# Edge counts with a split source one-hot, a table's weights loaded a stage earlier, and more slots for residual inputs, in a fused four-layer graph network

### Which function is being tuned?

```python
# degrees and aggregation, as each block needs them
count = segment_sum(one_hot(edge_type, 3), dst)                # (1250, 3)
inv   = where(count > 0, 1 / maximum(count, 1), 0)
agg   = segment_sum(xw[edge_type, src] * inv[dst, edge_type][:, None], dst)
# end of the first block: residual jobs with a bias
x = x + (concatenate([x, gat_out]) @ Wu + bu)
# relational layer 1: its input has a node-type embedding behind the features
h = concatenate([x, node_emb[node_type]], axis=-1)             # 768 + 128
out = agg(h @ w_rel1) + h @ w_root1 + b1
```

### What does the change do?

Counting: the source one-hot is 625 wide with three columns of ones behind it; which half of the nodes an edge's source lies in is coded as 0.5 in its key, and the key one-hot is 300 wide. Five weight blocks meet two halves of keys, ten matmuls a chunk; the last block has 128 columns and so gives the degrees in partitions 125 to 127. The first matmul into each bank starts it, and the tile loops are written out, with the tile's offset as an immediate. Degrees are 16-bit and reach their layout through a round trip to DRAM. The embedding table's weights, at a fixed address, are loaded in the stage that transposes the first block's last rows. In `split_products` x tiles have four slots and are asked for three tiles ahead; biases have two slots and the next job's is asked for behind its weights.

```diff
-PER_BANK = 3
 BANK = 512
-BANKS = (NT + PER_BANK) // PER_BANK
+BANKS = 4
+LOW = N // 2
+LB = NT // 2
+PLACES = {0: (0, 0), 1: (0, 1), 2: (0, 2), 5: (1, 0), 6: (1, 1), 3: (1, 2), 7: (2, 0), 8: (2, 1), 4: (3, 0), 9: (3, 1)}
 NEG = -1.0e30
 ROUND = 1.5 * 2.0 ** 23
...
         lo_i = sb("lo_i", [1, TILES], I32)
         hi_i = sb("hi_i", [1, TILES], I32)
-        src_col = sb("src_col", [P, CH + HOT - 1], F32)
-        key_col = sb("key_col", [P, CH + HOT - 1], F32)
-        node_iota = sb("node_iota", [P, N], F16)
-        q_iota = sb("q_iota", [P, Q], F16)
-        hot_src = sb("hot_src", [P, HOT, N], F16)
-        hot_key = sb("hot_key", [P, HOT, Q], F16)
+        upper = sb("upper", [CP, 2, P], F32)
+        src_col = sb("src_col", [P, CH + 2 * HOT], F32)
+        key_col = sb("key_col", [P, CH + 2 * HOT], F32)
+        node_iota = sb("node_iota", [P, LOW], F16)
+        q_iota = sb("q_iota", [P, 2, Q], F16)
+        q_base = sb("q_base", [P, Q], F16)
+        hot_src = sb("hot_src", [P, HOT, LOW + 3], F16)
+        hot_key = sb("hot_key", [P, HOT, 2 * Q], F16)
...
             def _(pool):
-                pool.iota(node_iota[:], [[1, N]], base=0, channel_multiplier=0,
+                pool.iota(node_iota[:], [[1, LOW]], base=0, channel_multiplier=0,
                           allow_small_or_imprecise_dtypes=True).then_inc(consts, 1)
-                pool.iota(q_iota[:], [[1, Q]], base=0, channel_multiplier=0,
+                pool.iota(q_base[:], [[1, Q]], base=0, channel_multiplier=0,
                           allow_small_or_imprecise_dtypes=True).then_inc(consts, 1)
+                pool.memset(hot_src[:, :, LOW:], 1.0).then_inc(consts, 1)
...
                 dve.wait_ge(edges_in, 48)
-                dve.wait_ge(consts, 5)
+                dve.wait_ge(consts, 6)
                 step(dve.tensor_copy(edges[:], edges_i[:]))
+                dve.tensor_copy(q_iota[:, 0], q_base[:])
...
                 step(dve.scalar_tensor_tensor(key[:], edges[:, 2], float(J), edges[:, 1], ALU.mult, ALU.add))
                 step(dve.scalar_tensor_tensor(key[:], base[:], float(REL - 1), key[:], ALU.mult, ALU.add))
+                step(dve.scalar_tensor_tensor(key[:], upper[:], 0.5, key[:], ALU.mult, ALU.add))
+                step(dve.scalar_tensor_tensor(edges[:, 0], upper[:], float(-LOW), edges[:, 0], ALU.mult, ALU.add))
...
                 used = dve.alloc_register("dve_used")
                 dve.reg_mov(used, 0)
-                with dve.Fori(0, TILES) as t:
-                    dve.wait_ge(key_shift, t + 1)
-                    lo = dve.value_load(lo_i[0:1, bass.ds(t, 1)], min_val=0, max_val=CH - HOT)
-                    hi = dve.value_load(hi_i[0:1, bass.ds(t, 1)], min_val=1, max_val=CH - 1)
+                for t in range(TILES):
+                    lo = dve.value_load(lo_i[0:1, t:t + 1], min_val=0, max_val=CH - HOT)
+                    hi = dve.value_load(hi_i[0:1, t:t + 1], min_val=HOT, max_val=CH)
                     with dve.Fori(lo, hi + 1, HOT) as c:
-                        g = dve.snap(used, min_val=0, max_val=TILES * CH)
-                        cols_at = [dve.snap(c + u, min_val=u, max_val=CH - 1 + u) for u in range(HOT)]
+                        g = dve.snap(used, min_val=0, max_val=TILES * 2 * CH)
+                        cols_at = [dve.snap(c + u, min_val=u, max_val=CH + HOT + u) for u in range(HOT)]
                         for u in range(HOT):
                             dve.wait_ge(hot_free, g + u + 1)
-                            dve.tensor_scalar(hot_src[:, u], node_iota[:], src_col[:, bass.ds(cols_at[u], 1)], None,
+                            dve.tensor_scalar(hot_src[:, u, :LOW], node_iota[:], src_col[:, bass.ds(cols_at[u], 1)], None,
                                               ALU.is_equal).then_inc(hot_ready, 1)
-                            dve.tensor_scalar(hot_key[:, u], q_iota[:], key_col[:, bass.ds(cols_at[u], 1)], None,
+                            dve.tensor_scalar(hot_key[:, u], q_iota[:].rearrange("p h q -> p (h q)"),
+                                              key_col[:, bass.ds(cols_at[u], 1)], float(-Q * t), ALU.subtract,
                                               ALU.is_equal).then_inc(hot_ready, 1)
                         dve.reg_add(used, used, HOT)
-                    dve.wait_ge(hot_ready, 2 * dve.snap(used, min_val=HOT, max_val=TILES * CH))
-                    dve.tensor_scalar(key_col[:], key_col[:], float(-Q), None, ALU.add).then_inc(key_shift, 1)
             @block.tensor
             def _(pe):
                 pe.sem_inc(hot_free, HOT)
...
                 used = pe.alloc_register("pe_used")
                 pe.reg_mov(used, 0)
-                def count_tile(n, v):
-                    lo = pe.value_load(lo_i[0:1, bass.ds(n, 1)], min_val=0, max_val=CH - HOT)
-                    hi = pe.value_load(hi_i[0:1, bass.ds(n, 1)], min_val=1, max_val=CH - 1)
+                def group(v, first):
+                    g = pe.snap(used, min_val=0, max_val=TILES * 2 * CH)
+                    for u in range(HOT):
+                        pe.wait_ge(hot_ready, 2 * g + 2 * u + 2)
+                        for b in range(LB):
+                            end = LOW + 3 if b == LB - 1 else (b + 1) * P
+                            for h in range(2):
+                                bank, at = PLACES[h * LB + b]
+                                ins = pe.matmul(ps[0:end - b * P, BANKS * v + bank, at * Q:(at + 1) * Q],
+                                                hot_src[:, u, b * P:end], hot_key[:, u, h * Q:(h + 1) * Q],
+                                                start=first and u == 0 and at == 0, stop=False, skip_group_check=True)
+                        ins.then_inc(hot_free, 1)
+                    pe.reg_add(used, used, HOT)
+                def bounds(n):
+                    return (pe.value_load(lo_i[0:1, n:n + 1], min_val=0, max_val=CH - HOT),
+                            pe.value_load(hi_i[0:1, n:n + 1], min_val=HOT, max_val=CH))
+                following = bounds(0)
+                for n in range(TILES):
+                    v = n % 2
+                    lo, hi = following
                     pe.wait_ge(acc_free, n + 1)
-                    for b in range(BANKS):
-                        pe.matmul(ps[0:P, BANKS * v + b, :PER_BANK * Q], k.zeros[0:P, 0:P], k.zeros[0:P, 0:PER_BANK * Q],
-                                  start=True, stop=False, skip_group_check=True)
-                    with pe.Fori(lo, hi + 1, HOT) as c:
-                        g = pe.snap(used, min_val=0, max_val=TILES * CH)
-                        for u in range(HOT):
-                            pe.wait_ge(hot_ready, 2 * g + 2 * u + 2)
-                            for b in range(NT + 1):
-                                hot = hot_src[:, u, b * P:(b + 1) * P] if b < NT else k.ones16[0:P, 0:P]
-                                at = b % PER_BANK * Q
-                                ins = pe.matmul(ps[0:P, BANKS * v + b // PER_BANK, at:at + Q], hot, hot_key[:, u],
-                                                start=False, stop=False, skip_group_check=True)
-                            ins.then_inc(hot_free, 1)
-                        pe.reg_add(used, used, HOT)
-                    for b in range(BANKS):
-                        ins = pe.matmul(ps[0:P, BANKS * v + b, 0:64], k.zeros[0:P, 0:P], k.zeros[0:P, 0:64],
+                    group(v, True)
+                    if n + 1 < TILES:
+                        following = bounds(n + 1)
+                    with pe.Fori(lo + HOT, hi + 1, HOT):
+                        group(v, False)
+                    for bank in range(BANKS):
+                        ins = pe.matmul(ps[0:P, BANKS * v + bank, 0:1], k.zeros[0:P, 0:P], k.zeros[0:P, 0:1],
                                         start=False, stop=True, skip_group_check=True)
                     ins.then_inc(acc_ready, 1)
-                with pe.Fori(0, TILES // 2) as i:
-                    for v in range(2):
-                        count_tile(2 * i + v, v)
-                if TILES % 2:
...
                     act.wait_ge(acc_ready, n + 1)
-                    for b0 in range(0, NT, PER_BANK):
-                        nb = min(PER_BANK, NT - b0)
-                        acc = ps[0:P, BANKS * v + b0 // PER_BANK, :nb * Q].rearrange("p (b r j) -> p b r j", b=nb, j=J)
-                        act.copy(k.counts[:, b0:b0 + nb, :, bass.ds(n * J, J)], acc)
-                    at = NT % PER_BANK * Q
-                    sums = ps[0:P, BANKS * v + NT // PER_BANK, at:at + Q].rearrange("p (r j) -> p r j", j=J)
-                    act.copy(k.degrees[:, :, bass.ds(n * J, J)], sums).then_inc(acc_free, 1)
+                    def part(bank, at, cnt):
+                        return ps[0:P, BANKS * v + bank, at * Q:(at + cnt) * Q].rearrange("p (b r j) -> p b r j", b=cnt, j=J)
+                    cols = bass.ds(n * J, J)
+                    act.copy(k.counts[:, 0:3, :, cols], part(0, 0, 3))
```

(109 more changed lines are left out.)

58 lines of the change are left out of this document (26 added, 32 removed).

### What does the profiler show before the change?

The page is one execution under the profiler, slowest core; times in us unless marked ns, Lnnn a source line. Parts: engine busy times, 40 slices in busy tenths (PEclk is TensorE's granted clock), DMA queues, the critical chain, the costliest instruction groups (busy, mean ns, idle before and its releaser), DMA issues. The chain is left out here.

```text
span 3891.1 us, 55147 instructions
## 1 busy us (share of the span) xinstructions
PE 3285.8 (84%) x21624; PEld 3118.0 (80%) x21625; DVE 1737.9 (45%) x3384; ACT 1154.1 (30%) x2053; POOL 540.9 (14%) x692
## 2 busy tenths in 40 slices
PE   7957588574999478895776979999999999999898
PEld 7847587573998477785676559999999999999898
DVE  6785884844232476765656731222231222311112
ACT  2343232323343333232422522223231222312222
POOL 0001000010210252111321011111112112110110
PEclk9958796787999689997788989999999999999999
DMA  2212200022112222111223222233232222222312
GB/s 69 55 23 39 46 26 9 20 87 89 43 43 59 84 39 51 52 30 57 63 52 90 65 64 65 63 89 88 76 90 68 66 76 65 71 58 57 105 53 69
DMA packets 286606, 235.06 MB, mean 60 GB/s; under 512 B 112842, under 2 KB 272528, under 8 KB 286320
## 3 DMA queue, kind: packets, MB, share of 16 engines
q1 hardware_dynamic: 173370, 165.60, 16.0%
q10 hardware_dynamic: 112950, 65.63, 6.1%
HBM read 197.24 MB, written 33.95 MB: 59 GB/s over the span
## 5 line engine op out<-in xcount | busy, mean ns | idle before, releaser
L3122 PE MATMUL psum<-p_w_hi,h_lo 128*125 128x384 f32 (+1 forms) x1680 | 533.5, 318 | 44.5 <-POOL p_w_lo L2891 31.7
L3123 PE MATMUL psum<-p_w_lo,h_hi 128*125 128x384 f32 (+1 forms) x1680 | 531.2, 316 | 0.0
L3125 PE MATMUL psum<-p_w_hi,h_hi 128*125 128x384 f32 (+1 forms) x1680 | 530.7, 316 | 0.0
L3183 PE MATMUL psum<-p_c_st,p_v_lo 125*128 125x312 f32 (+1 forms) x1800 | 510.2, 309 | 13.9 <-ACT p_c_st L2950 13.9
L2267 PE MATMUL psum<-v,g_e 125*125 125x193 f32 (+4 forms) x2320 | 427.2, 343 | 102.3 <-DVE g_e L2067 102.1
L3183 PE MATMUL psum<-p_c_st,p_v_hi 125*128 125x312 f32 (+1 forms) x1800 | 508.6, 308 | 0.0
L2267 PEld LDWEIGHTS psum<-v,g_e 125*125 125x125 f32 x2320 | 385.4, 202 | 135.3 <-DVE g_e L2067 59.0
L2950 ACT CAST p_c_st<-p_c 125x624 fp32r<-125x624 uint16 (+2 forms) x450 | 285.7, 679 | 393.0 <-DMA p_c<-c_dram 214.4
L3122 PEld LDWEIGHTS psum<-p_w_hi,h_lo 128*125 128x125 f32 x1680 | 316.0, 188 | 50.1 <-POOL p_w_lo L2891 29.3
L3032 DVE TENSOR_TENSOR p_v_lo<-psum,p_v_hi 125x384 fp32r<-125x384 f32 (+1 forms) x210 | 109.1, 520 | 549.3 <-ACT p_v_hi L2966 549.3
L3183 PEld LDWEIGHTS psum<-p_c_st,p_v_lo 125*128 125x128 f32 x1800 | 337.6, 190 | 16.0 <-ACT p_c_st L2950 16.0
(11 more groups left out here) (280 smaller groups left out, 5929.1 us busy)
## 6 DMA issues: line engine op xcount, KB each, us to landing
p_c<-c_dram ACTq DMA_DIRECT2D x45, 761.7 KB
p_w_raw<-in_L_gnn_w_rel_dram SPq DMA_DIRECT2D x96, 192.0 KB
p_c<-c_dram ACTq DMA_DIRECT2D x30, 610.4 KB
p_c<-c_dram ACTq DMA_DIRECT2D x15, 766.6 KB
p_w_raw<-in_L_gnn_W_dram SPq DMA_DIRECT2D x84, 128.0 KB
c_dram<-counts SPq DMA_DIRECT2D x15, 610.4 KB
p_scale<-inv_dram SPq DMA_DIRECT2D x54, 156.0 KB
t_rows<-x_dram SPq DMA_DIRECT2D x20, 375.0 KB
```

What stands on the lines that cost most here:

```text
L3122: pe.matmul(prod, lo[:, b, cols], w_hi[:, slot, :w], start=(b == 0), stop=False)
L3123: pe.matmul(prod, hi[:, b, cols], w_lo[:, slot, :w], start=False, stop=False)
L3125: ins = pe.matmul(prod, hi[:, b, cols], w_hi[:, slot, :w], start=False, stop=end)
L3183: return pe.matmul(ps[:, 2 + u % UB, :n], v[:, b, off:off + size], counts_at[:, :n], start=start, stop=stop, skip_group_check=True)
```

### How fast was the old version?

| what | value |
|---|---|
| median of 3 runs | 3890.21 us (3887.41 to 3918.21) |
| the profiled execution's own time / its span | 3892.95 us / 3891.1 us |
| TensorE matmuls / weight loads busy | 3285.8 us (84%) / 3118.0 us (80%) |
| VectorE / ScalarE / GpSimd busy | 1737.9 / 1154.1 / 540.9 us |
| 15 to 212 us, counting: PE / DVE / ACT busy | 176.71 / 136.60 / 60.06 of 197.00 us |
| matmuls against the ones (one a chunk) | 200 |
| 212 to 251 us, finishing the counts: PE / DVE busy | 13.42 / 29.09 of 39.00 us |
| the same stage: DMA issues of the last counts / each degree pass (L412, L415) / last two mask pieces start / last inverse (L432) starts | 212.61 to 225.55 / 4.06 us / 247.32 us / 250.21 us |
| 787 to 798 us, transposing for the first block's end: PE / DVE busy | 6.53 / 4.15 of 11.00 us |
| 903 to 970 us, transposing for the second block: PE / DVE / ACT busy | 18.86 / 26.82 / 24.19 of 67.00 us |
| the same stage: statistics of its first four row tiles start | 913.30, 916.18, 919.08, 921.99 us |
| 1955 to 2128 us, residual jobs of the third block: PE / DVE busy | 130.65 / 98.76 of 173.00 us |

### Faster or slower?

Faster: a run takes 1.6% less time than it did.

The changed kernel takes 3828.78 us (median of 4 runs, 3827.39 to 3838.59) against 3892.04 us of the kernel before (4 runs, 3887.41 to 3918.21): a ratio of 0.9839, 95% interval 0.9819 to 0.9859, or 63 us less. The forecast was 3831 us, 3808 to 3862. The profiled execution took 3828.04 us, its span is 3826.2 us; TensorE's matmuls are busy for 3257.8 us (85%), its weight loads for 3095.4 us, VectorE for 1708.0 us, ScalarE for 1160.4 us.

The account below looks back on a forecast made before the run. TensorE was taken to pace counting and the matmul stages, and to wait for transfers in the table's transposing stage. Terms: 30 - 4 + 24 - 5 + 14 = 59 us gained, so 3831 us, range 3808 to 3862.

Parts of the forecast that it names:

- Counting: Counting, 25 tiles of eight chunks: shorter gaps and fewer matmuls, less added preparation and branches, a net gain of 30 us.
- the eleventh matmul of each chunk: Counting: ten matmuls instead of eleven take 0.065 us off each of 200 chunks, 13 us.
- the term of 29: Counting, between tiles: of about 2 us on TensorE about 0.85 stays, 1.15 saved a tile, 29 us.
- The 12 us for preparation and branches: Counting: added preparation and branches in longer code give back perhaps 12 us of the gain.
- VectorE's one-hots: Counting, between tiles: TensorE waits for one-hots, which VectorE starts only at 104.64; part of the gap of about 2 us.
- The rival of the forecast: Counting loops written out 25 times stall on new code, 5 us a tile, 125 us: about 3926 us; slower by over 1%, 0.04.
- Finishing the counts: After counting: the round trip of scattered two-byte degrees queues behind count stores, may end after the mask; 4 us lost.
- The table's weights: Transposing stage with the table: TensorE waits 41.7 us; rows then pace it at about 3 us a tile; 24 us gained.
- The early load: First block's transposing stage: issuing the loads outlasts its 11 us and delays the next stage's weights; 5 us lost.
- Residual jobs: Product stage with residual jobs: four x slots and earlier biases cut TensorE's 32.3 us of waits; 14 us gained.
- two tiles of lead: Residual jobs: near 6 us more lead for x tiles hides the short waits and half of the 12.0 us one.

### Why was the prediction right, and in which terms it missed?

The forecast was 59 us, in five terms; measured were 63. The main cause of the gain is TensorE's work in counting: it sets its own pace there, so what was taken from it came off. With counting and finishing put back as before, the changed kernel took 3861.5 us in place of 3828.8, 33 us, over half of the whole.

**Counting: 42 us less 12 for preparation and branches, so 30.** The forecast took 29 us from the gap between two tiles and 13 us from the eleventh matmul of each chunk. From closing to closing of a tile 7.66 us became 6.18 us, over 24 intervals 35.4 us. Eight chunks take 5.38 us in place of 5.75, which is 9 us over 25 tiles and not 13, because a matmul with its weight load now takes 0.067 us and took 0.065. The rest of a tile, its pauses, clears and closings, fell from 1.9 to 0.8 us, which is 28 us: so the term of 29 came as forecast. Put back one at a time, the four bank-clearing matmuls cost 19.0 us and an eleventh matmul a chunk 13.4 us. The remaining 3 us are about what one tile lost before the change, and the forecast did not name the cause: one pause of 1.86 us was followed by a granted clock of 0.66 for 5 us, and that tile took 10.41 us where its neighbours took 7.3. After the change the clock stayed at full speed through counting; that the shorter pauses kept it there is likely and was not tested by itself.

The 12 us for preparation and branches are the term that was mis-sized: the first one-hot starts at 17.64 us against 17.62, and tiles take 6.0 to 6.6 us but for two of 7.0 and a last one of 5.5. What preparation there is did not come on top of the remaining gap, it is that gap: 10.9 us of pauses in mid-tile, mostly 0.3 to 0.5 us each and at most 1.2, while TensorE's sequencer reads the next tile's bounds (16.0 us of pauses between tiles before). The forecast also named VectorE's one-hots as what TensorE waits for between tiles. That step did not hold: the profile gives "issue" as the reason of these pauses before the change, and after it the one-hots that a chunk behind such a pause needed were done 1.6 us before the pause ended. The rival of the forecast, stalls on new code at 5 us a tile, did not come. On the clears, the Trainium skill's "PSUM — Partial Sum Buffer", section "The four PSUM rules", says that the first matmul of an accumulation clears the written-marks of the whole bank it writes into; by that rule one starting matmul serves three accumulations in a bank, and no clearing matmul is needed. The trace agrees as far as it can: the 0.97 us of clears a tile are gone and nothing stands in their place.

**Finishing the counts: 4 us lost to the round trip of the degrees.** The step failed in its reason and was too large. The degrees were back at 208.99 us, and the mask went on until 215.2. From the last closing to the store of the inverses are 43.2 us where there were 40.8, a loss of 2.4 us; 2.1 us of it is, by the rows, the addition of two halves of the degrees (2.11 us) which stands on VectorE ahead of the additions that lead to the mask.

**The table's weights: 24 us gained.** The stage fell from 63.5 to 40.2 us, and with the late load put back it took 62.7. The size held, and the reasoning for the stage's start: TensorE waited 41.7 us but only 23 came off, because the rows arrive 3 us apart and are the next limit. That is so for the first four of them; from 888.6 us on VectorE works without a pause and sets the pace, 3.3 us a row tile at first.

**The early load: 5 us lost to the next stage's weights.** The step failed: the products behind took 109.2 us with the early load, 108.8 before and 109.4 with the load put back late, and the first of them starts 3.6 us into its stage in all three. The 8.63 us of issue for the embeddings were read as their own cost. They were time in a full queue, behind ten row tiles of 375 KB (6.30 us there again with the load put back late); in an empty queue they take 0.97 us, the weights 1.9, and all is issued 3.3 us after the stage began.

**Residual jobs: 14 us gained.** The direction held and the term was too large. The stage fell by 8.0 us (246 to 254 us in five profiles with the new slots, 258 and 262 in two with the old), and with the product stages put back the kernel took 3836.2 us, 7.4 more, which by itself is within noise. What came off were VectorE's waits for biases, 7.8 us, and its shorter waits for x tiles. The forecast gave two tiles of lead, 6 us, off a wait of 12.0 us; that wait became 11.1 us. The forecast took the x tile as the only thing that is late. The wait comes from two scatters of 1,250 single numbers in the same queue, which hold it for some 10 us, most of that time at 1 to 3 GB/s; a third scatter makes the next longest wait, 8.7 us. Everything behind them is late: x tiles, which now have four slots, and result stores, which still have two, so that VectorE's wait of 12.8 us for an x tile became one of 11.7 us for a store. With the three vectors written as runs of ten numbers (their readers left as they were, so for the time alone) TensorE's waits fell from 24.6 to 8.7 us and the stage by 17.4 us. The Trainium skill says in "DMA: Bandwidth & Descriptors", section "Specifications", that a transfer needs at least 512 bytes to run at line rate; the trace agrees, with 2,353 of 2,527 packets under 512 bytes from 1944 to 1953 us while the rate fell from 127 to 1 GB/s.

The misses, against the profiles: 5 us more than forecast came from counting, 2 less were lost in finishing and 5 less to the early load; 1 less came from the table's stage and 6 less from the residual jobs. Together they make 5 to 6 us, the distance from 59 to the 64.9 between the two spans.

### What carries over to other kernels?

Before a slot is added, list all that stands behind the same queue: more slots on one side move the wait to the side that has fewest, here from loads to stores. A long DMA issue in a trace may be the backlog and not the transfer; look at what was issued just ahead before its time is charged to a move. A row that names what a pause waited for names the semaphore that came last; look up when the operand that was needed was done, and what the engine's own sequencer did meanwhile. Where TensorE sets its own pace, each matmul removed is worth its start-to-start time and can be summed, and where it waits for rows, a hidden load brings only the difference to the next limit.

### What did the runs show of the hardware that was not expected?

Two DMAs of 5 KB in single numbers kept the queue from about 1944 to 1953 us, with the 16 engines busy for some 55% of it, and blocked the sequencer that issues: a 128 KB load issued behind them took 5.00 us to issue, against 0.46 us when the vectors went as runs. Loops written out 25 times on TensorE and VectorE, 80 matmuls a tile with a branch in the middle, ran at nearly the pace of the looped code: 0.067 us a matmul with its weight load, against 0.065.

TensorE's clock bore on a stage of small matmuls. In the kernel before, and again with its counting put back, the granted clock fell behind a pause of 1.86 and 1.80 us early in counting, to 0.66 from 65 to 70 us and to 0.72 from 64 to 70 us; with the clock at its lower level chunks lay 1.37 us apart in place of 0.72. In the six kernels with the new counting it stayed at 1.00 from 25 to 174 us.

Reading two loop bounds into registers and entering the loop took TensorE's sequencer 1.5 us (64.20 to 65.70). Matmuls already issued covered all but 0.3 us of it; with the reads between two tiles, as before the change, the pause was 0.8 us in the tile at 104.60.
